# The last unit's columns in three pieces instead of two, with the masked offset added to the residual ahead of its end

## The chip, the cores and the metric

The kernel runs on one core of a Trainium2 chip. The metric is the device time of one execution in microseconds (us), as a median of several runs. TensorE is called PE below, VectorE DVE, ScalarE ACT, GpSimd POOL, SyncE SP.

## What is computed

For each of 32 batches b, `x[b]` is a 128 x 2048 matrix (float32). A small network on `cond_128` gives eight attention weights per batch; they mix eight 128 x 128 matrices into `agg_w[b]` and eight bias rows into `agg_b[b]`. The rest is

```
h   = agg_w[b] @ x[b] + agg_b[b]                     # 128 x 2048
hits = softmax(h @ centroids.T * 10) > 0.01
query_sel = any hit of the row;  cluster_sel = any hit of the cluster
dense = h @ weight.T + bias                          # weight 2048 x 2048
out = x + where(query_sel & cluster_sel[assignments], dense, 0)
```

The kernel reorders the product: it makes `z = x[b] @ weight.T` first and mixes it with `agg_w[b]` afterwards, so `dense = agg_w[b] @ z + agg_b[b] * rowsum(weight) + bias`. The part `agg_b * rowsum + bias` is called the offset.

## The kernel before

Inputs and weights are split in 1024 x 1024 quarters, and seven products by Strassen's scheme (seven "phases" of 16 "units", `STEPS` = 112) stand for eight. A unit makes a 128 x 1024 product over `KH` = 8 blocks `kt` of the inner dimension. Every float32 operand is split into a rounded part (`hi`) and a rest (`lo`) in fp32r, and each product is three matmuls: hi by hi, hi by lo, lo by hi. One matmul writes at most 512 columns, one bank of PSUM (`BANK`). `z_ps` is a ring of three accumulators of two banks each; `e_ps` is a fourth pair of banks.

A unit of a finishing phase goes through this chain:

1. PE: 24 matmuls per 512 columns into `z_ps` (L1250).
2. DVE adds the partial result that was read back into `c_buf` (`combine`, L883).
3. ACT rounds it to `z_hi` (L746), DVE makes the rest `z_lo` (`split_block`, L892).
4. PE mixes it with `agg` (`mix`, L1215): three matmuls per 512 columns into `e_ps`.
5. DVE makes the offset in `temp` (`make_offset`, L905), adds `e_ps` (`add_dense`, L911), multiplies by the two masks (`mask_dense`, L919), and adds the result to `fin`, which holds the loaded residual `x` (`add_residual`, L927).
6. POOL issues the store of `fin` to `out` (`store_fin`, L660). SP issues all loads.

`STREAM` is the list of (unit, kt, banks) that PE walks, one entry after the other. Dictionaries of positions in it (`COMBINE_AT`, `Z_LO_AT`, `MIX_AT`, `FINISH_AT`, `FIN_LOAD_AT`) tell each engine at which entry it writes which step into its queue. Each engine runs its queue in order and waits on semaphores; the positions set the order in a queue and no times. The finished blocks are numbered f = 0 to 63; the last is `FINAL` = 63, the unit before it `FINAL - 1`.

The last unit (`LAST`) is treated apart. Its stream entries go through the 512 columns of bank 0 first and then through those of bank 1, 24 matmuls each. DVE, ACT and PE handle each half in instructions of their own: `combine_half` (L935), the ACT cast (L829), `split_half` (L940), `mix` of one bank, `add_half` (L947), `mask_half` (L954), `residual_half` (L962). DVE's queue after the stream is written out by hand at L1146 to L1159, with the steps of `FINAL - 1` in between. PE mixes half 0 ahead of the last three matmuls of half 1 (L1301), and half 1 after everything else (L1304). Two stores of 256 KB each are issued by POOL (L689), which then waits for their landing (L693).

Of the kernel before, what the change touches and what calls it, by code (L numbers as in the profile page):

```python
# [222 lines left out]
def adaln_ffn_kernel(nc, x, xT, w, w_rows, cent, small_in, wk_T, ffn_bias, assignments, out):  # L223
# [9 lines left out]
    with ExitStack() as ctx, ExitStack() as early:  # L233
# [249 lines left out]


# [157 lines left out]

        @block.gpsimd
        def _(pool):
# [40 lines left out]
            a, e = columns_of(FINAL)  # L685
            slot = FINAL % FIN_RING
            for c in range(2):
                pool.wait_ge(fin_ready, FINAL + 1 + c)
                nc.gpsimd.dma_start(out[batch_of(FINAL), :, a + c * BANK:a + (c + 1) * BANK],  # L689
                             fin[:, slot, BANKS[c]]).then_inc(fin_out[slot], 16)  # L690
            for slot in range(FIN_RING):
                stores = len(range(slot, FINAL + 1, FIN_RING)) + (slot == FINAL % FIN_RING)
                pool.wait_ge(fin_out[slot], 16 * stores)  # L693

        @block.scalar
        def _(act):
# [128 lines left out]
            for c in range(2):  # L825
# [3 lines left out]
                nc.scalar.copy(z_hi[:, BANKS[c]], c_buf[:, FINAL_SLOT, BANKS[c]]).then_inc(z_hi_ready, 1)  # L829

        @block.vector
        def _(dve):
# [110 lines left out]
            def add_half(c):
                t = temp[:, FINAL % 2, BANKS[c]]
                dve.wait_ge(offset_ready, FINAL + 1)
                dve.wait_ge(dense_made, FINAL + 1 + c)
                nc.vector.tensor_tensor(t, t, e_ps[:, c, :], ALU.add).then_inc(dense_drained, 1)  # L947
# [410 lines left out]
```

## Time and profile before

| | us |
|---|---|
| median of 3 runs (lowest, highest) | 1429.38 (1429.19, 1430.3) |
| the profiled execution, its own time | 1434.05 |
| its span in the trace | 1432.2 |
| PE busy in the span | 1401.8 (98%) |
| DVE busy | 1089.6 (76%) |
| ACT busy | 395.7 (28%) |
| POOL busy | 87.5 (6%) |

The trace covers 1432.2 of the profiled execution's 1434.05 us; the other 1.85 us lie around it. All positions below are microseconds from the start of the span. A matmul's duration contains filling and draining the array, so successive matmuls overlap; the time that one takes in a stream is the distance from its start to the next start.

### The profile page before, as it was taken

How to read it: one execution, taken by the hardware profiler on the slowest of the kernel's cores; microseconds unless marked ns; L12 is line 12 of the kernel's file. 1: busy time of each engine (PE TensorE's matmuls, PEld its weight loads, DVE VectorE, ACT ScalarE, POOL GpSimd, SP SyncE). 2: the span in 40 equal slices, each digit the busy share in tenths (PEclk: the TensorE clock that was granted, in tenths of full speed). 3: DMA queues.
4: the chain of work that ended last, by engine and by line, in shares of the span. 5: the costliest groups of instructions: out<-in, count | busy, mean ns of one | idle time of the engine just before them, and what ended most of it. 6: DMA issues, size and time to landing. Idle time of an engine off the chain costs nothing.

```text
span 1432.2 us, 16739 instructions
## 1 busy us (share of the span) xinstructions
PE 1401.8 (98%) x6420; PEld 1160.0 (81%) x6420; DVE 1089.6 (76%) x1148; ACT 395.7 (28%) x500; POOL 87.5 (6%) x173
## 2 busy tenths in 40 slices
PE   6999999999999999999999999999999999999997
PEld 5888888888888788888888878888778888788886
DVE  6886778676765988889879886355488898997776
ACT  5445544564333112222112221010221222211110
POOL 0000000000000000000000001001000000000000
PEclk9999999999999999999999999999999999999998
DMA  8457745656428779879988988999887775887541
GB/s 293 171 198 248 255 143 182 247 204 216 170 87 331 274 275 349 300 285 344 324 291 311 350 296 317 303 358 336 296 311 268 273 276 196 303 302 257 201 143 74
DMA packets 112464, 370.92 MB, mean 259 GB/s; under 512 B 12528, under 2 KB 24960, under 8 KB 112384
## 3 DMA queue, kind: packets, MB, share of 16 engines
q1 hardware_dynamic: 89328, 285.95, 56.5%
q0 software_dynamic: 23056, 83.90, 15.4%
q8 instruction: 51, 0.84, 0.2%
q14 instruction: 29, 0.24, 0.1%
HBM read 281.70 MB, written 88.09 MB: 258 GB/s over the span
## 4 chain that ended last, share of the span: by engine, by line
PE 86%; DVE 6%; DMA 4%; issue 2%; ACT 1%; SPq 0%; POOL 0%; DVEq 0%; ACTq 0%; POOLq 0%
PE z_ps L1250 75%; PE e_ps L1215 6%; PE e_ps L1174 4%; DMA w_raw<-in_w 3%; DVE w_lo L871 1%; DVE w_raw L866 1%; DMA partial_n<-c_buf 1%; DVE c_buf L883 1%; DMA x_raw<-in_xT 1%; DVE temp L919 1%; DVE temp L911 1%; DVE z_lo L892 1%; DVE x_lo L859 0%; DVE x_raw L841 0%; PE e_ps L1191 0%
## 5 line engine op out<-in xcount | busy, mean ns | idle before, releaser
L1250 PE MATMUL z_ps<-w_hi,x_hi 128*128 128x512 f32 x1792 | 560.6, 393 | 15.2 <-ACT w_hi L721 8.7
L1250 PE MATMUL z_ps<-w_lo,x_hi 128*128 128x512 f32 x1792 | 556.2, 391 | 2.1 <-DVE w_lo L871 2.1
L1250 PE MATMUL z_ps<-w_hi,x_lo 128*128 128x512 f32 x1792 | 555.2, 390 | 0.0
L1250 PEld LDWEIGHTS z_ps<-w_lo,x_hi 128*128 128x128 f32 x1792 | 337.2, 188 | 75.2 <-DVE w_lo L871 3.7
L1250 PEld LDWEIGHTS z_ps<-w_hi,x_hi 128*128 128x128 f32 x1792 | 329.7, 189 | 82.0 <-issue 10.8
L1250 PEld LDWEIGHTS z_ps<-w_hi,x_lo 128*128 128x128 f32 x1792 | 337.4, 188 | 71.4
L707 ACT CAST x_hi<-x_raw 128x1024 fp32r<-128x1024 f32 x80 | 84.2, 1052 | 576.0 <-PE z_ps L1250 549.6
L883 DVE TENSOR_TENSOR c_buf<-c_buf,z_ps 128x1024 f32<-128x1024 f32 x95 | 114.5, 1218 | 81.3 <-PE z_ps L1250 80.2
L911 DVE TENSOR_TENSOR temp<-temp,e_ps 128x1024 f32<-128x1024 f32 x63 | 76.8, 1218 | 75.1 <-PE e_ps L1215 74.9
L721 ACT CAST w_hi<-w_raw 128x1024 fp32r<-128x1024 f32 x56 | 58.6, 1050 | 178.8 <-DVE w_raw L866 142.2
L859 DVE TENSOR_TENSOR x_lo<-x_raw,x_hi 128x1024 fp32r<-128x1024 f32 x80 | 97.5, 1219 | 4.1 <-ACT x_hi L707 4.1
L1215 PE MATMUL e_ps<-z_hi,agg 128*128 128x512 f32 x256 | 92.2, 400 | 5.8 <-DVE z_lo L892 3.7
L871 DVE TENSOR_TENSOR w_lo<-w_raw,w_hi 128x1024 fp32r<-128x1024 f32 x56 | 68.4, 1222 | 34.2 <-ACT w_hi L721 34.1
L919 DVE SCALAR_TENSOR_TENSOR temp<-temp,query_sel,row_mask 128x1024 f32<-128x1024 f32 x63 | 80.9, 1285 | 2.2
L972 DVE TENSOR_TENSOR dx_lo<-x_raw,dx_hi 128x1024 fp32r<-128x1024 f32 x64 | 78.0, 1220 | 5.9 <-ACT dx_hi L759 5.9
L746 ACT CAST z_hi<-c_buf 128x1024 fp32r<-128x1024 f32 x63 | 66.2, 1051 | 58.0 <-DVE c_buf L883 41.1
L905 DVE SCALAR_TENSOR_TENSOR temp<-rb,agg_b 128x1024 f32<-128x1024 f32 x64 | 81.7, 1278 | 0.0
L892 DVE TENSOR_TENSOR z_lo<-c_buf,z_hi 128x1024 fp32r<-128x1024 f32 x63 | 77.0, 1222 | 4.9 <-ACT z_hi L746 4.9
L759 ACT CAST dx_hi<-x_raw 128x1024 fp32r<-128x1024 f32 x64 | 67.3, 1051 | 48.5 <-PE e_ps L1174 45.8
L927 DVE TENSOR_TENSOR fin<-fin,temp 128x1024 f32<-128x1024 f32 x63 | 77.2, 1225 | 2.2
L859 DVE TENSOR_TENSOR x_lo<-c_buf,x_hi 128x1024 fp32r<-128x1024 f32 x31 | 37.9, 1223 | 51.1 <-ACT x_hi L707 51.1
L866 DVE TENSOR_TENSOR w_raw<-w_raw 128x1024 f32<-128x1024 f32 x40 | 48.8, 1220 | 25.8 <-DMA w_raw<-in_w 25.8
(109 smaller groups left out, 936.7 us busy)
## 6 DMA issues: line engine op xcount, KB each, us to landing
x_raw<-in_xT SPq DMA_DIRECT2D x190, 512.0 KB, 6.5
w_raw<-in_w SPq DMA_DIRECT2D x96, 512.0 KB, 5.9
c_buf<-partial_m SPq DMA_DIRECT2D x64, 512.0 KB, 5.1
fin<-in_x SPq DMA_DIRECT2D x64, 512.0 KB, 5.4
out<-fin POOLq DMA_DIRECT2D x63, 512.0 KB, 4.9
partial_m<-c_buf POOLq DMA_DIRECT2D x32, 512.0 KB, 2.9
w_raw<-in_w_rows SPq DMA_DIRECT2D x32, 512.0 KB, 4.6
partial_n<-c_buf POOLq DMA_DIRECT2D x32, 512.0 KB, 6.8
```

The lines of the kernel that those rows point to most:

```text
L707: nc.scalar.copy(x_hi[:, n % S_RING, :], x_of(n)).then_inc(x_hi_ready, 1)
L859: nc.vector.tensor_tensor(x_lo[:, n % S_RING, :], x_of(n), x_hi[:, n % S_RING, :].bitcast(F32), ALU.subtract).then_inc(x_lo_ready, 1)
L871: nc.vector.tensor_tensor(w_lo[:, j % W_RING, :], raw_of((ph, kt, 0)), w_hi[:, j % W_RING, :].bitcast(F32), ALU.subtract).then_inc(w_lo_re ...
L883: made = nc.vector.tensor_tensor(got, got, z_of(n)[:, :, :], ALU.add)
L892: nc.vector.tensor_tensor(z_lo[:, :], c_buf[:, PLAN[n, 0][0], :], z_hi[:, :].bitcast(F32), ALU.subtract).then_inc(z_lo_ready, 1)
L905: nc.vector.scalar_tensor_tensor(out=temp[:, f % 2, :], in0=rb[:, 0, :], scalar=agg_b[:, b:b + 1], in1=rb[:, 1, :], op0=ALU.mult, op1=ALU. ...
L911: nc.vector.tensor_tensor(two(temp[:, f % 2, :]), two(temp[:, f % 2, :]), e_ps[:, :, :], ALU.add).then_inc(dense_drained, 1)
L919: nc.vector.scalar_tensor_tensor(out=temp[:, f % 2, :], in0=temp[:, f % 2, :], scalar=query_sel[:, b:b + 1], in1=row_mask[:, a:e], op0=ALU ...
L927: nc.vector.tensor_tensor(fin[:, slot, :], fin[:, slot, :], temp[:, f % 2, :], ALU.add).then_inc(fin_ready, 1)
L972: nc.vector.tensor_tensor(to, of.rearrange("p b (k t) -> p b k t", k=CHUNK), hi, ALU.subtract).then_inc(dx_lo_ready, 1)
L1215: last = nc.tensor.matmul(e_ps[:, c, :], agg[:, slot, wt, :], zt[:, BANKS[c]], start=(i == 0), stop=(i == 2))
L1250: last = nc.tensor.matmul(z_of(n)[:, c, :], xt[:, s, kt * P:(kt + 1) * P], wt[:, j % W_RING, c * BANK:(c + 1) * BANK], start=(kt == 0 and ...
```

## The change

The columns of the last unit are cut as `PIECES` = 0 to 512, 512 to 768, 768 to 1024. The third piece gets an accumulator of its own: its `z` goes to bank 0 of `z_ps0` (the accumulator of unit `LAST - 2`), its mixed result to bank 1 of the same; pieces 0 and 1 use the two banks of `z_ps2` and of `e_ps`. PE mixes piece 0 after 9 of the 24 matmuls of piece 2 have been issued, and pieces 1 and 2 after the stream.

DVE makes the offset of `FINAL` ahead of `split_block(FINAL - 1)`, and a new step `begin_final` behind it multiplies this offset by the masks and adds it to `fin`, over all 1024 columns. At the end of each piece only two instructions are left, `mask_piece` (which reads the mixed result from PSUM, masks it and writes it to `temp`) and `finish_piece` (which adds `temp` to `fin`), where each half had three. The offset of `FINAL - 1` is made one unit earlier, too.

The three last stores are issued by SP in place of POOL, which only waits for the earlier ones. Two entries of `FIN_LOAD_AT` have other positions; the order in SP's queue stays as it was.

```diff
+PIECES = [(0, 512), (512, 768), (768, 1024)]
@@ make_stream
-                stream += [(n, kt, (c,)) for c in range(2) for kt in range(KH)]
+                stream += [(n, kt, (c,)) for c in range(len(PIECES)) for kt in range(KH)]
...
+FIN_LOAD_AT[END[LAST - 3] + 8] = FIN_LOAD_AT.pop(END[LAST - 2] + 4)
+FIN_LOAD_AT[END[LAST - 2] + 8] = FIN_LOAD_AT.pop(END[LAST - 1] + 4)
...
+        def piece_z(c):
+            return z_of(LAST)[:, c, 0:PIECES[c][1] - PIECES[c][0]] if c < 2 else z_of(LAST - 2)[:, 0, 0:BANK // 2]
+        def piece_e(c):
+            return e_ps[:, c, 0:PIECES[c][1] - PIECES[c][0]] if c < 2 else z_of(LAST - 2)[:, 1, 0:BANK // 2]
@@ sync
+            for c, (first, end) in enumerate(PIECES):
+                sp.wait_ge(fin_ready, FINAL + 1 + c)
+                sp.dma_start(out[batch_of(FINAL), :, a + first:a + end], fin[:, slot, piece(c)]).then_inc(pieces_out, 16)
+            sp.wait_ge(pieces_out, 16 * len(PIECES))
@@ gpsimd
-            for c in range(2):
-                pool.wait_ge(fin_ready, FINAL + 1 + c)
-                nc.gpsimd.dma_start(out[batch_of(FINAL), :, a + c * BANK:a + (c + 1) * BANK],
-                             fin[:, slot, BANKS[c]]).then_inc(fin_out[slot], 16)
@@ vector
+            def begin_final():
+                ...
+                nc.vector.scalar_tensor_tensor(out=t, in0=t, scalar=query_sel[:, b:b + 1], in1=row_mask[:, a:e],
+                                               op0=ALU.mult, op1=ALU.mult).then_inc(begin_masked, 1)
+                dve.wait_ge(begin_masked, 1)
+                dve.wait_ge(fin_in[slot], landed(FINAL, FIN_RING))
+                nc.vector.tensor_tensor(fin[:, slot, :], fin[:, slot, :], t, ALU.add).then_inc(fin_begun, 1)
...
-                    split_block(place(Z_LO_AT[at]))
-                    make_offset(place(Z_LO_AT[at]))
+                    f = place(Z_LO_AT[at])
+                    if f == FINAL - 1:
+                        make_offset(FINAL)
+                        split_block(f)
+                        begin_final()
+                    else:
+                        split_block(f)
+                        make_offset(f)
+                    if f == FINAL - 2:
+                        make_offset(FINAL - 1)
...
+            def mix_piece(c):
+                slot = FINAL % AGG_RING
+                pe.wait_ge(z_lo_ready, FINAL + 1 + c)
+                ...
+                for i, (wt, zt) in enumerate(((0, z_hi), (0, z_lo), (1, z_hi))):
+                    last = nc.tensor.matmul(piece_e(c), agg[:, slot, wt, :], zt[:, piece(c)], start=(i == 0), stop=(i == 2))
@@ tensor
-                if at == END[LAST] - 1:
-                    pe.wait_ge(z_lo_ready, FINAL + 1)
-                    mix(FINAL, (0,), dense_made)
-            pe.wait_ge(z_lo_ready, FINAL + 2)
-            mix(FINAL, (1,), dense_made)
+                if at == BEGIN[LAST] + 18:
+                    mix_piece(0)
+            mix_piece(1)
+            mix_piece(2)
```

In the lists of instructions, line numbers of the changed kernel are its own: L903, L912, L925, L931, L939 and L947 there are L883, L892, L905, L911, L919 and L927 of the kernel before. DVE's queue where the last unit begins, before:

```order
L883 TENSOR_TENSOR c_buf<-c_buf,z_ps 128x1024
L892 TENSOR_TENSOR z_lo<-c_buf,z_hi 128x1024
L905 SCALAR_TENSOR_TENSOR temp<-rb,agg_b 128x1024 x2
L935 TENSOR_TENSOR c_buf<-c_buf,z_ps 128x512
L911 TENSOR_TENSOR temp<-temp,e_ps 128x1024
```

And the same place in the changed kernel, where L958 and L962 are `begin_final` and L968 is `combine_piece`:

```order
L903 TENSOR_TENSOR c_buf<-c_buf,z_ps 128x1024
L925 SCALAR_TENSOR_TENSOR temp<-rb,agg_b 128x1024
L912 TENSOR_TENSOR z_lo<-c_buf,z_hi 128x1024
L958 SCALAR_TENSOR_TENSOR temp<-temp,query_sel,row_mask 128x1024
L962 TENSOR_TENSOR fin<-fin,temp 128x1024
L931 TENSOR_TENSOR temp<-temp,e_ps 128x1024
L968 TENSOR_TENSOR c_buf<-c_buf,z_ps 128x512
```

One offset has gone to the unit before, the other stands ahead of the split, two whole-width instructions are new, and the add of `e_ps` for `FINAL - 1` now stands ahead of the first combine of the last unit.

The end of DVE's queue before, from the last whole-width instruction (the residual add of `FINAL - 1`):

```order
L927 TENSOR_TENSOR fin<-fin,temp 128x1024
L947 TENSOR_TENSOR temp<-temp,e_ps 128x512
L935 TENSOR_TENSOR c_buf<-c_buf,z_ps 128x512
L954 SCALAR_TENSOR_TENSOR temp<-temp,query_sel,row_mask 128x512
L940 TENSOR_TENSOR z_lo<-c_buf,z_hi 128x512
L962 TENSOR_TENSOR fin<-fin,temp 128x512
L947 TENSOR_TENSOR temp<-temp,e_ps 128x512
L954 SCALAR_TENSOR_TENSOR temp<-temp,query_sel,row_mask 128x512
L962 TENSOR_TENSOR fin<-fin,temp 128x512
```

And in the changed kernel (L968 combine, L973 split, L983 mask, L990 finish):

```order
L947 TENSOR_TENSOR fin<-fin,temp 128x1024
L968 TENSOR_TENSOR c_buf<-c_buf,z_ps 128x256
L983 SCALAR_TENSOR_TENSOR temp<-e_ps,query_sel,row_mask 128x512
L973 TENSOR_TENSOR z_lo<-c_buf,z_hi 128x256
L968 TENSOR_TENSOR c_buf<-c_buf,z_ps 128x256
L990 TENSOR_TENSOR fin<-fin,temp 128x512
L973 TENSOR_TENSOR z_lo<-c_buf,z_hi 128x256
L983 SCALAR_TENSOR_TENSOR temp<-e_ps,query_sel,row_mask 128x256
L990 TENSOR_TENSOR fin<-fin,temp 128x256
L983 SCALAR_TENSOR_TENSOR temp<-z_ps,query_sel,row_mask 128x256
L990 TENSOR_TENSOR fin<-fin,temp 128x256
```

The second half's column range is handled in two lots of 256, and the instruction that added `e_ps` to `temp` is gone from both ends.

The end of PE's queue before (L1250 makes `z`, L1215 mixes; the number behind `z_ps` is the accumulator):

```order
L1215 MATMUL e_ps<-z_hi,agg 128x512
L1215 MATMUL e_ps<-z_lo,agg 128x512
L1215 MATMUL e_ps<-z_hi,agg 128x512
L1250 MATMUL z_ps2<-w_hi,x_hi 128x512
L1250 MATMUL z_ps2<-w_lo,x_hi 128x512
L1250 MATMUL z_ps2<-w_hi,x_lo 128x512
L1215 MATMUL e_ps<-z_hi,agg 128x512
L1215 MATMUL e_ps<-z_lo,agg 128x512
L1215 MATMUL e_ps<-z_hi,agg 128x512
```

And in the changed kernel (L1299 makes `z`, L1262 mixes):

```order
L1299 MATMUL z_ps0<-w_hi,x_hi 128x256
L1299 MATMUL z_ps0<-w_lo,x_hi 128x256
L1299 MATMUL z_ps0<-w_hi,x_lo 128x256
L1262 MATMUL e_ps<-z_hi,agg 128x256
L1262 MATMUL e_ps<-z_lo,agg 128x256
L1262 MATMUL e_ps<-z_hi,agg 128x256
L1262 MATMUL z_ps0<-z_hi,agg 128x256
L1262 MATMUL z_ps0<-z_lo,agg 128x256
L1262 MATMUL z_ps0<-z_hi,agg 128x256
```

The mix of piece 0 has moved 15 matmuls ahead of the stream's end, and two mixes of 256 columns stand where one of 512 stood.

## Rows read from the trace of the kernel before

**Rows 1.** The chain that ended last, shares of the span by engine.

```profile
PE 86%; DVE 6%; DMA 4%; issue 2%; ACT 1%; SPq 0%; POOL 0%; DVEq 0%; ACTq 0%; POOLq 0%
```

**Rows 2.** Timeline, PE: start, duration, engine, line, output and inputs, count.

```profile
1415.90 0.39 PE L1250 MATMUL z_ps<-w_hi,x_lo 128*128 128x512 f32 x1
1416.13 0.40 PE L1250 MATMUL z_ps<-w_hi,x_hi 128*128 128x512 f32 x1
...
1422.06 0.39 PE L1250 MATMUL z_ps<-w_hi,x_lo 128*128 128x512 f32 x1
1424.61 0.63 PE L1215 MATMUL e_ps<-z_hi,agg 128*128 128x512 f32 x1 [2.16 <-DVE z_lo L940]
...
1425.46 0.63 PE L1215 MATMUL e_ps<-z_hi,agg 128*128 128x512 f32 x1
```

**Rows 3.** Timeline, DVE, ACT and POOL, in the last unit (brackets: idle before, and its releaser).

```profile
1410.73 1.05 ACT L746 CAST z_hi<-c_buf 128x1024 fp32r<-128x1024 f32 x1 [11.26 <-DVE c_buf L883]
...
1412.95 2.47 DVE L905 SCALAR_TENSOR_TENSOR temp<-rb,agg_b 128x1024 f32<-128x1024 f32 x2
...
1416.33 0.69 DVE L935 TENSOR_TENSOR c_buf<-c_buf,z_ps 128x512 f32<-128x512 f32 x1 [0.90 <-PE z_ps L1250]
...
1416.93 1.21 DVE L911 TENSOR_TENSOR temp<-temp,e_ps 128x1024 f32<-128x1024 f32 x1
...
1422.49 0.69 DVE L935 TENSOR_TENSOR c_buf<-c_buf,z_ps 128x512 f32<-128x512 f32 x1
...
1423.21 0.62 ACT L829 CAST z_hi<-c_buf 128x512 fp32r<-128x512 f32 x1 [5.53 <-DVE c_buf L935]
1423.86 0.69 DVE L940 TENSOR_TENSOR z_lo<-c_buf,z_hi 128x512 fp32r<-128x512 f32 x1
...
1426.92 0.75 DVE L954 SCALAR_TENSOR_TENSOR temp<-temp,query_sel,row_mask 128x512 f32<-128x512 f32 x1
1427.70 0.69 DVE L962 TENSOR_TENSOR fin<-fin,temp 128x512 f32<-128x512 f32 x1
1428.91 0.54 POOL L689 DMA_DIRECT2D out<-fin  x1 [2.92 <-DVE fin L962]
```

**Rows 4.** One line, the stores L689: issue to landing, and below the end of POOL's program.

```profile
DMA to landing us min/median/max: 2.6/2.6/2.6
...
L233 POOLq COMPARE_BRANCH  x1: 33/33/33, 1431.5 to 1431.5; - x1
```

**Rows 5.** Timeline, PE, the first of eight matmuls of 256 columns, and the next of 512.

```profile
62.48 0.28 PE L1174 MATMUL e_ps<-dx_hi,c_w 128*128 128x256 f32 x1
...
63.44 0.39 PE L1250 MATMUL z_ps<-w_hi,x_hi 128*128 128x512 f32 x1
```

**Rows 6.** Single lines with 256 columns or their loads: ns min, median, max.

```profile
L1174 PEld LDWEIGHTS e_ps<-dx_hi,c_w x256: 186/192/192, 32.0 to 418.3; 128*128 128x128 f32 x128
...
L977 DVE TENSOR_TENSOR dt_lo<-e_ps,dt_hi x16: 416/424/425, 47.4 to 419.3; 128x256 fp32r<-128x256 f32 x16
...
L765 ACT CAST dt_hi<-e_ps x16: 372/372/374, 47.0 to 418.9; 128x256 fp32r<-128x256 f32 x16
```

**Rows 7.** DMA issues from 1395 to 1410 us: the last residual load.

```profile
fin<-in_x SPq DMA_DIRECT2D x1, 512.0 KB, 3.5
```

**Rows 8.** Stretches: length, PE, PEld, DVE, ACT, POOL busy, granted PE clock, DMA share.

```profile
62.00:75.00 13.00, 13.00 (x74) 11.33 (x73) 11.30 (x19) 3.39 (x4) 0.53 (x1) 1.00 0.34 135
...
1422.45:1424.60 2.15, 0.00 (x0) 0.00 (x0) 2.13 (x5) 0.62 (x1) 0.00 (x0) 1.00 0.62 248
1424.60:1426.10 1.50, 1.48 (x3) 0.66 (x3) 0.55 (x1) 0.00 (x0) 0.54 (x1) 0.57 0.00 0
```

**Rows 9.** Timeline of one SP store and its producer; landing times of that line (L617).

```profile
422.39 0.29 DVE L1036 TENSOR_TENSOR agg<-agg_w,agg 128x128 fp32r<-128x128 f32 x1
...
422.71 0.33 SPq L617 DMA_DIRECT2D agg_all<-agg  x1
...
DMA to landing us min/median/max: 1.7/2.1/6.2
```

More of the change, by code:

```diff
@@ L823, in _ @@
                     nc.scalar.copy(row_turned[:, :], turned_ps).then_inc(row_turned_ready, 1)
-            for c in range(2):
+            for c in range(len(PIECES)):
                 act.wait_ge(block_ready, FINAL + 1 + c)
@@ L939, in split_half @@
                 dve.wait_ge(z_hi_ready, FINAL + 1 + c)
-                nc.vector.tensor_tensor(z_lo[:, BANKS[c]], c_buf[:, FINAL_SLOT, BANKS[c]], z_hi[:, BANKS[c]].bitcast(F32),
+                nc.vector.tensor_tensor(z_lo[:, piece(c)], c_buf[:, FINAL_SLOT, piece(c)], z_hi[:, piece(c)].bitcast(F32),
                                         ALU.subtract).then_inc(z_lo_ready, 1)
[L943 to L947, printed above, removed]
@@ L958, in residual_half, with finish_piece @@
-            def residual_half(c):
+                first, end = PIECES[c]
+                dve.wait_ge(dense_made, FINAL + 1 + c)
+                dve.wait_ge(fin_begun, 1)
+                nc.vector.scalar_tensor_tensor(out=temp[:, FINAL % 2, piece(c)], in0=piece_e(c),
+                                               scalar=query_sel[:, b:b + 1], in1=row_mask[:, a + first:a + end],
+                                               op0=ALU.mult, op1=ALU.mult).then_inc(masked_ready, 1)
+            def finish_piece(c):
@@ L959, in residual_half @@
                 slot = FINAL % FIN_RING
                 dve.wait_ge(masked_ready, FINAL + 1 + c)
-                dve.wait_ge(fin_in[slot], landed(FINAL, FIN_RING))
-                nc.vector.tensor_tensor(fin[:, slot, BANKS[c]], fin[:, slot, BANKS[c]], temp[:, FINAL % 2, BANKS[c]],
+                nc.vector.tensor_tensor(fin[:, slot, piece(c)], fin[:, slot, piece(c)], temp[:, FINAL % 2, piece(c)],
                                         ALU.add).then_inc(fin_ready, 1)
@@ L1145, in _ @@
                         nc.vector.tensor_copy(row_mask[:, a:a + BANK], z_of(f"mask{half}")[:, c, :]).then_inc(mask_ready, 1)
[L1146 to L1147 removed]
             add_dense(FINAL - 1)
[L1149 removed]
+            combine_piece(0)
             mask_dense(FINAL - 1)
+            split_piece(0)
             add_residual(FINAL - 1)
[L1152 to L1159 removed]
+            combine_piece(1)
+            mask_piece(0)
+            split_piece(1)
+            combine_piece(2)
+            finish_piece(0)
+            split_piece(2)
+            mask_piece(1)
+            finish_piece(1)
+            mask_piece(2)
+            finish_piece(2)
         @block.tensor
@@ L1203, in mix_dots, with mix @@
                 last.then_inc(scores_made, 1)
-            def mix(f, banks, signal):
+            def mix(f):
                 slot = f % AGG_RING
@@ L1212, in mix @@
                     pe.wait_ge(sel_ready, 1)
-                for c in banks:
+                for c in range(2):
                     for i, (wt, zt) in enumerate(((0, z_hi), (0, z_lo), (1, z_hi))):
@@ L1239, in _ @@
                     pe.wait_ge(w_lo_ready, j + 1)
+                if n == LAST and kt == 0 and banks == (2,):
+                    pe.wait_ge(block_ready, place(LAST - 2) + 1)
                 for i, (xt, wt) in enumerate(((x_hi, w_hi), (x_hi, w_lo), (x_lo, w_hi))):
```

61 lines of the change are left out of this document (30 added, 31 removed).

## The prediction

> **What bounds the kernel now.** I read the chain that ended last first: 86% of the span is PE, 6% DVE [rows 1]. PE streams nearly without a gap up to the last matmul of the last unit, so nothing that other engines gain before that point moves the time. What is left is the end, in the timeline of the last 20 us. PE's last `z` matmul starts at 1422.06 and ends at 1422.45 [rows 2]. From there everything runs in series on 512 columns: combine 1422.49, ACT cast 1423.21, split 1423.86 [rows 3], mix 1424.61 with its end at 1425.46 + 0.63 = 1426.09 [rows 2], then three DVE instructions whose last ends at 1427.70 + 0.69 = 1428.39, and the store from POOL at 1428.91 [rows 3], landed 2.6 us later at 1431.51, where POOL wakes [rows 4]. 0.67 us of closing work end the span at 1432.18. In short: 5.94 us from PE's end to the last sum, 3.12 from there to the landing, 0.67 to close. The change works on the first two, and lengthens PE's part a little.
>
> **PE's last unit.** Up to the end of piece 0 nothing differs: 24 matmuls of 512 columns, the last at 1415.90, the next at 1416.13 [rows 2]. The other 24 of 512 columns become 48 of 256. The trace has such matmuls: eight of them take 63.44 - 62.48 = 0.96 us, 0.120 each [rows 5], against 0.23 for 512 columns. So pieces 1 and 2 take 48 x 0.120 = 5.76 us and the mix of piece 0 3 x 0.23 = 0.69. Piece 1 ends at 1416.13 + 24 x 0.12 = 1419.01, nine matmuls later is 1420.09, mix 0 runs to 1420.78, and the fifteenth matmul after it starts at 1420.78 + 14 x 0.12 = 1422.46 and ends 0.28 later [rows 5], at 1422.74. Before it was 1422.45: **a loss of 0.29**.
>
> This holds if weight loads stay hidden. A load's own duration is 0.19 us [rows 6], longer than 0.120, and yet the eight matmuls of L1174, each with a load of its own, started 0.120 apart: loads overlap each other and the matmuls there. The Trainium skill, "TensorE: Matmul & The Clock Gate", section "The mechanism", says that a weight load overlaps matmuls in flight only when it goes to another row group of the array. Every load here covers all 128 rows, so by that rule each load would stand between two matmuls; the distance in rows 5 speaks against it. It is kept as a rival below.
>
> **The steps ahead of piece 0 on DVE.** The extra offset moves to a pause. What stands in DVE's queue ahead of `FINAL - 1`'s add is now: combine, offset, split, and the two instructions of `begin_final`. ACT's cast ends at 1410.73 + 1.05 = 1411.78 [rows 3]; by then DVE has done combine and offset, so the split starts at the same time as before and its reader, PE, has no new wait. Split to 1413.0, masked offset 1.28, add to `fin` 1.22 (whole-width durations from the 1412.95 and 1416.93 rows [rows 3], 2.47 being two of 1.28 that overlap by 0.09): 1415.5. The residual that this add needs was issued at about 1400.2 and landed 3.5 us later [rows 7], some ten us early; SP's load order is unchanged. The mix of `FINAL - 1` ends near 1415.6, so its add runs 1415.7 to 1416.9, and the first combine, queued behind it now, starts at about 1416.85, where it was 1416.33 [rows 3]. Half a microsecond late: piece 0's z_lo is then ready at about 1419.35 (mask of `FINAL - 1` from 1417.45, split at 1418.65 for 0.69). PE asks for it at 1420.09, so 0.7 us of cover hide it, and the cost is nothing. If that cover were gone, every further 0.1 us would be 0.1 on the end.
>
> **From PE's end to the last sum.** Prices for 256 columns: DVE add or subtract 0.42, ACT cast from PSUM 0.37 [rows 6]. The cast here reads SBUF; 1.05 for 1024 and 0.62 for 512 columns [rows 3] extrapolate to 0.41, which I take (bounds 0.37 and 0.62). No row shows a masking instruction of 256 columns: it lies between 0.42 and the 0.75 of 512 columns [rows 3]. 512 columns cost 0.06 more than an add of the same width, so I take 0.48. Gaps between engines are 0.02 to 0.06 in rows 3, DVE instructions that don't depend on each other start 0.08 before the other's end.
> Combine 2: 1422.78 to 1423.20. Cast: to 1423.63. DVE meanwhile does `finish_piece(0)`, 512 columns, 1423.12 to 1423.80, so the split of piece 2 starts at 1423.73, 0.1 later than it could, and ends at 1424.15. PE starts mix 2 at 1424.21: 2 x 0.12 + 0.28 = 0.52, end at 1424.73. `mask_piece(1)` and `finish_piece(1)` (0.48 and 0.42) run beside that and free DVE at about 1424.92. Mask 2: to 1425.40. Finish 2: 1425.43 to 1425.85. That is 3.11 us after PE's end in place of 5.94: **a gain of 2.83**. Of it about 1.3 is half-width in five steps (4 x 0.27 and 0.21), 0.7 the add that is gone, the rest the mix, shorter and at full clock.
> The mix's clock: before, PE had been idle for 2.16 us, and the mix ran at a granted clock of 0.57 on average, mostly the lower level, 1.2 GHz [rows 8], at 0.425 a matmul [rows 2]. In the changed kernel PE is busy until 1423.1 (mix 1 needs no wait), idles 1.1 us, and is done by 1424.7, so I take the full clock. At the lower one mix 2 takes 2 x 0.21 + 0.41, 0.3 more, of which 0.2 reach the end.
>
> **The store.** POOL started 1428.91 - 1428.39 = 0.52 after the last sum and landed 2.6 later: 3.12. SP's store L617 (128 KB, as the last piece is) starts at 422.71, 0.03 after its producer's end at 422.68, and such stores land after 1.7 us at least, 2.1 in the median and 6.2 at most, most of them beside other traffic [rows 9]. At the end there is none but the two pieces before, issued about 2.0 and 0.85 us earlier. I take 1.7, the row without neighbours, and 0.03: 1.73 against 3.12, **a gain of 1.39**; with the median 0.99.
> The Trainium skill, "DMA: Bandwidth & Descriptors", section "Latency and other measured facts", gives first bytes at about 0.6 us from a store of SP's kind and 1 us from GpSimd's, with most of the fixed cost in the write's confirmation, which both share. By that page the saving would be 0.4 for the queue and 0.3 for the bytes, an estimate of 1.9 us to landing, and the end 0.2 later than mine.
>
> **Sum.** -0.29 + 2.83 + 1.39 = 3.93 us. The span would be 1432.18 - 3.93 = 1428.25, the profiled execution 1434.05 - 3.9 = 1430.1, and the median, which lies 4.7 below the profiled execution, **1429.38 - 3.9 = 1425.5 us**. A measurement of this kernel tells 0.2%, 2.9 us, from no change, so the threshold is 1426.5, and one microsecond of error would take the gain below it. One part of it may be absent from the unprofiled runs: if the mix of the kernel before ran at full clock there, 0.63 of the gain goes, and the time is 1426.1. With the cast at 0.62, the mask at 0.75 and the median landing as well, some 0.2 + 0.3 + 0.4 are lost: 1426.4. The lower end: execution spread (1429.19 is the fastest of three) and a landing nearer 1.4, 1424.8.
>
> **The rivals.**
> *SP stores no faster than POOL.* For it: L617's landings spread up to 6.2 us [rows 9], and the wait for the data to be confirmed may be what both share. Against it: the minimum, 0.9 below POOL's 2.6. Then only 1.39 is missing: 1426.8. 10%.
> *DVE is late for piece 0.* The two whole-width instructions in front use up the cover of 0.7 us. It decides if the first combine starts after 1417.5, from a slip of 0.7 against my schedule; PE then waits at mix 0. A slip of 1.7 costs 1.0: 1426.5. 5%.
> *Weight loads bound the narrow matmuls.* If each needed its load's 0.19 us for itself [rows 6], 48 of them cost 48 x 0.068 = 3.3 more: 1428.8, no difference to be told. Against it rows 5. 4%.
> *The narrow matmuls are slower than before altogether.* If load and matmul are strictly one after the other, each takes 0.19 + 0.12 = 0.31, and 48 x 0.19 = 9.0 are added on PE's path: 1434.5, slower than before. It decides from 0.120 + 3.9/48 = 0.20 us a matmul. It is what the rule of the Trainium skill, "TensorE: Matmul & The Clock Gate", section "The mechanism", would make of this kernel. For it: the stationary operand changes every one or two matmuls in both places, but L1174's is the same for two in a row. Against it: 0.120 in rows 5, with the clock at 1.00 [rows 8]. 2%.
>
> **How the numbers follow.** Forecast 1425.5 with 77%, of which nearly all lies under 1426.5; rivals 10, 5, 4 and 2%, and 2% for what I don't see. Faster by over 0.2%: 0.77 less 0.02, and half of the second rival, 0.78. Slower: the last rival and half of the rest, 0.03. Within: 0.19. The range reaches from 1424.8 over the first two rivals to 1427.0.
>
> **What would show it.** In the changed profile: matmuls of 256 columns 0.12 apart and PE's last `z` matmul ending within 0.1 of 1422.7 (relative to the start of the last unit, 13.5 us); no idle time of PE before mix 0; mix 2 at full clock after an idle time of about 1.1; 3.1 us from PE's end to the last sum; SP's issue within 0.1 of it and a landing in under 2.1. Wrong would be: a distance near 0.19 or 0.31, a landing of 2.6 or more, or DVE's first combine later than 1.2 us after piece 0.

## The result, and the profile after

| | before | after |
|---|---|---|
| median, us (runs) | 1429.32 (22) | 1426.57 (22) |
| lowest to highest | 1425.86 to 1433.87 | 1423.77 to 1430.15 |
| profiled execution: time, span | 1434.05, 1432.2 | 1427.11, 1425.3 |
| ratio after / before, 95% interval | | 0.9978 (0.9971 to 0.9986) |

The changed kernel is 0.22% faster, 2.75 us by the medians and 2.0 to 4.1 by the interval, against a forecast of 1425.5 in a range of 1424.8 to 1427.0. The spans of the two profiled executions differ by 6.9 us, far more than that. To see what belongs to the change, everything below is counted from the first matmul of the last unit, 1409.27 us before and 1406.48 after: up to there both kernels issue nearly the same instructions (two moved offsets and two moved load positions excepted). The 2.8 us between these two numbers are scatter: the second traces of the two kernels have 1405.30 and 1404.27 there (last section).

The profile page of the changed kernel, its span and the chain that ended last by engine, which answer to [rows 1]:

```profile
span 1425.3 us, 16803 instructions
PE 87%; DVE 6%; DMA 4%; issue 2%; ACT 1%; SPq 0%; DVEq 0%; ACTq 0%
```

The timeline of PE in the last unit, in answer to [rows 2]. Matmuls of 256 columns are 0.12 us apart, piece 1 follows piece 0 without a gap, the mix of piece 0 waits for nothing, and the last mix follows 1.10 us of idle time (the number in brackets, with the instruction that ended the wait):

```profile
1413.11 0.39 PE L1299 MATMUL z_ps<-w_hi,x_lo 128*128 128x512 f32 x1
1413.34 0.28 PE L1299 MATMUL z_ps<-w_hi,x_hi 128*128 128x256 f32 x1
1413.45 0.28 PE L1299 MATMUL z_ps<-w_lo,x_hi 128*128 128x256 f32 x1
...
1417.29 0.40 PE L1262 MATMUL e_ps<-z_hi,agg 128*128 128x512 f32 x1
...
1419.65 0.28 PE L1299 MATMUL z_ps<-w_hi,x_lo 128*128 128x256 f32 x1
...
1421.38 0.38 PE L1262 MATMUL z_ps<-z_hi,agg 128*128 128x256 f32 x1 [1.10 <-DVE z_lo L973]
1421.61 0.28 PE L1262 MATMUL z_ps<-z_lo,agg 128*128 128x256 f32 x1
1421.72 0.28 PE L1262 MATMUL z_ps<-z_hi,agg 128*128 128x256 f32 x1
```

The timeline of DVE, in answer to [rows 3]. The first combine is the 1414.05 row; the last piece runs from 1419.97 to 1422.61 + 0.42 = 1423.03:

```profile
1414.05 0.68 DVE L968 TENSOR_TENSOR c_buf<-c_buf,z_ps 128x512 f32<-128x512 f32 x1
...
1415.85 0.68 DVE L973 TENSOR_TENSOR z_lo<-c_buf,z_hi 128x512 fp32r<-128x512 f32 x1
...
1419.97 0.42 DVE L968 TENSOR_TENSOR c_buf<-c_buf,z_ps 128x256 f32<-128x256 f32 x1 [0.70 <-PE z_ps L1299]
1420.31 0.69 DVE L990 TENSOR_TENSOR fin<-fin,temp 128x512 f32<-128x512 f32 x1
1420.91 0.42 DVE L973 TENSOR_TENSOR z_lo<-c_buf,z_hi 128x256 fp32r<-128x256 f32 x1
1421.24 0.48 DVE L983 SCALAR_TENSOR_TENSOR temp<-e_ps,query_sel,row_mask 128x256 f32<-128x256 f32 x1
...
1422.10 0.48 DVE L983 SCALAR_TENSOR_TENSOR temp<-z_ps,query_sel,row_mask 128x256 f32<-128x256 f32 x1
1422.61 0.42 DVE L990 TENSOR_TENSOR fin<-fin,temp 128x256 f32<-128x256 f32 x1
```

The last stores, which answer to [rows 4] and [rows 9]. First SP's timeline (SPq is the DMA queue of SyncE), the pieces 1 and 2, the second issued at 1422.21 + 1.19 - 0.33 = 1423.07:

```profile
1422.21 1.19 SPq L666 DMA_DIRECT2D out<-fin  x2
```

then the view of their one line, whose landing times cover the three of them:

```profile
DMA to landing us min/median/max: 1.8/1.9/2.3
```

and the end of SP's program:

```profile
L239 SPq COMPARE_BRANCH  x1: 33/33/33, 1424.9 to 1424.9; - x1
```

### The profile page after: what moved, and what is told of

Same layout as the page of the kernel before. It is cut to its first block, busy times and chain, and to the rows that moved or that the text cites. A ratio compares the mean times of both kernels' runs of the same rounds, so it can differ in the third digit from the quotient of the medians.

```text
span 1425.3 us, 16803 instructions
## 1 busy us (share of the span) xinstructions
PE 1400.2 (98%) x6447; PEld 1160.4 (81%) x6447; DVE 1090.9 (77%) x1152; ACT 395.9 (28%) x501; POOL 86.6 (6%) x171
## 4 chain that ended last, share of the span: by engine, by line
PE 87%; DVE 6%; DMA 4%; issue 2%; ACT 1%; SPq 0%; DVEq 0%; ACTq 0%
PE z_ps L1299 76%; PE e_ps L1252 6%; PE e_ps L1211 4%; DMA w_raw<-in_w 3%; DVE w_lo L891 1%; DVE w_raw L886 1%; DVE c_buf L903 1%; DMA x_raw<-in_xT 1%; DMA partial_n<-c_buf 1%; DVE temp L939 1%; DVE temp L931 1%; DVE z_lo L912 1%; PE e_ps L1228 0%; DVE x_lo L879 0%; DVE x_raw L861 0%
## 5 line engine op out<-in xcount | busy, mean ns | idle before, releaser
L1299 PE MATMUL z_ps<-w_hi,x_hi 128*128 128x512 f32 (+1 forms) x1800 | 561.4, 392 | 13.9 <-ACT w_hi L741 8.4
L1299 PE MATMUL z_ps<-w_lo,x_hi 128*128 128x512 f32 (+1 forms) x1800 | 556.8, 389 | 2.1 <-DVE w_lo L891 2.1
L1299 PE MATMUL z_ps<-w_hi,x_lo 128*128 128x512 f32 (+1 forms) x1800 | 556.2, 389 | 0.0
L1299 PEld LDWEIGHTS z_ps<-w_lo,x_hi 128*128 128x128 f32 x1800 | 338.4, 188 | 74.8 <-DVE w_lo L891 3.7
L1299 PEld LDWEIGHTS z_ps<-w_hi,x_lo 128*128 128x128 f32 x1800 | 338.6, 188 | 71.0
L1299 PEld LDWEIGHTS z_ps<-w_hi,x_hi 128*128 128x128 f32 x1800 | 331.0, 189 | 80.2 <-issue 10.4
L903 DVE TENSOR_TENSOR c_buf<-c_buf,z_ps 128x1024 f32<-128x1024 f32 x95 | 114.4, 1218 | 80.4 <-PE z_ps L1299 79.3
L931 DVE TENSOR_TENSOR temp<-temp,e_ps 128x1024 f32<-128x1024 f32 x63 | 76.8, 1218 | 73.6 <-PE e_ps L1252 73.4
L939 DVE SCALAR_TENSOR_TENSOR temp<-temp,query_sel,row_mask 128x1024 f32<-128x1024 f32 x63 | 80.9, 1285 | 2.2
L925 DVE SCALAR_TENSOR_TENSOR temp<-rb,agg_b 128x1024 f32<-128x1024 f32 x64 | 81.7, 1278 | 0.0
L912 DVE TENSOR_TENSOR z_lo<-c_buf,z_hi 128x1024 fp32r<-128x1024 f32 x63 | 76.9, 1221 | 3.8 <-ACT z_hi L766 3.8
L947 DVE TENSOR_TENSOR fin<-fin,temp 128x1024 f32<-128x1024 f32 x63 | 77.2, 1225 | 2.2
```

Of the source, the lines that this page charges most:

```text
L903: made = nc.vector.tensor_tensor(got, got, z_of(n)[:, :, :], ALU.add)
L912: nc.vector.tensor_tensor(z_lo[:, :], c_buf[:, PLAN[n, 0][0], :], z_hi[:, :].bitcast(F32), ALU.subtract).then_inc(z_lo_ready, 1)
L925: nc.vector.scalar_tensor_tensor(out=temp[:, f % 2, :], in0=rb[:, 0, :], scalar=agg_b[:, b:b + 1], in1=rb[:, 1, :], op0=ALU.mult, op1=ALU. ...
L931: nc.vector.tensor_tensor(two(temp[:, f % 2, :]), two(temp[:, f % 2, :]), e_ps[:, :, :], ALU.add).then_inc(dense_drained, 1)
L939: nc.vector.scalar_tensor_tensor(out=temp[:, f % 2, :], in0=temp[:, f % 2, :], scalar=query_sel[:, b:b + 1], in1=row_mask[:, a:e], op0=ALU ...
L947: nc.vector.tensor_tensor(fin[:, slot, :], fin[:, slot, :], temp[:, f % 2, :], ALU.add).then_inc(fin_ready, 1)
```

## The experiments

The columns of this table count from the start of the last unit to the end of PE's last `z` matmul, to the end of its last mix, to the last sum on DVE, and to the end of the span; then the start itself, and the ratio to the kernel before where it was timed. The end of the span is that of the last instruction, to 0.01 us. The expectations reckon with spans rounded to 0.1 us, so their ends differ from this column by up to 0.05 (22.93 for 22.91, 18.82 for 18.81, 18.68 for 18.72). The end of `z` of the run with fillers is left out, since the fillers follow it directly. The row of the reordered version has the first of its two traces, and the ratio of the run that was timed.

| kernel | z | mix | sum | end | start | ratio (95%) |
|---|---|---|---|---|---|---|
| before | 13.18 | 16.82 | 19.12 | 22.91 | 1409.27 | |
| before, second trace | 13.18 | 16.30 | 18.60 | 22.39 | 1405.30 | |
| changed | 13.45 | 15.52 | 16.55 | 18.81 | 1406.48 | 0.9978 (0.9971 to 0.9986) |
| changed, again | 13.45 | 15.52 | 16.55 | 18.81 | 1404.27 | 0.9970 (0.9959 to 0.9981) |
| SP stores alone | 13.18 | 16.63 | 18.94 | 21.64 | 1404.00 | 0.9993 (0.9985 to 1.0002) |
| changed, POOL stores | 13.45 | 15.52 | 16.56 | 19.87 | 1406.57 | 0.9980 (0.9971 to 0.9990) |
| changed, two halves | 13.18 | 16.31 | 17.82 | 20.52 | 1405.58 | 0.9986 (0.9974 to 0.9998) |
| early offset alone | 13.18 | 16.98 | 18.50 | 22.35 | 1404.90 | 0.9999 (0.9990 to 1.0007) |
| before with fillers | | 16.30 | 18.60 | 22.39 | 1403.42 | 0.9992 (0.9983 to 1.0001) |
| DVE 1.1 us late | 13.99 | 16.06 | 17.09 | 19.35 | 1404.26 | |
| pieces 320, 192 | 13.89 | 15.83 | 16.68 | 18.85 | 1404.41 | 0.9972 (0.9962 to 0.9981) |
| pieces 384, 128 | 14.51 | 16.54 | 17.26 | 19.32 | 1407.99 | 0.9973 (0.9961 to 0.9986) |
| DVE reordered | 13.45 | 15.48 | 16.46 | 18.72 | 1405.72 | 0.9974 (0.9960 to 0.9987) |

My theory was that the gain is the local sum of the prediction, whole, and that the median's 2.75 is that sum blurred by scatter. The rival was that more than one microsecond of it is absent from most executions.

**The changed kernel again** (no edit), and **the kernel before again**:

> The changed kernel once more, against the kernel before on the same chip. Its trace shows 18.82 us from the start of the last unit to the end of the span where the kernel before has 22.91, a gain of 4.1; the median fell by 2.75. Theory A (the gain is whole, executions scatter by some us in the part ahead of the last unit): 2.9 to 5.2 us faster here, and 18.8 again from the last unit's start. Theory B (1.2 us are lost in most executions, by a last mix of the kernel before that usually runs at full clock, or by a longer part ahead of the last unit): 2.0 to 2.9 us faster.

> The kernel before once more, for a second trace. Theory A (only the clock of the last mix differs between executions in the end): 22.3 (full clock) to 22.95 us (lower level) from the last unit's start to the end. Rival (the first trace had an unusually long end): under 22.0. The last unit begins anywhere from 1403 to 1410 us in either case.

The changed kernel's end took 18.81 us, as in the first trace, and the median fell by 4.2 us (1430.04 to 1425.82), the ratio's interval reaching from 2.7 to 5.9 us. The kernel before has an end that does vary: 22.39 in its second trace, with its last mix at full clock throughout, against 22.91. PE's timeline of the second trace, where the distances are 0.34 and 0.24 and [rows 2] has 0.42:

```profile
1420.63 0.50 PE L1215 MATMUL e_ps<-z_hi,agg 128*128 128x512 f32 x1 [2.16 <-DVE z_lo L940]
1420.97 0.40 PE L1215 MATMUL e_ps<-z_lo,agg 128*128 128x512 f32 x1
1421.21 0.39 PE L1215 MATMUL e_ps<-z_hi,agg 128*128 128x512 f32 x1
```

So the local gain is 3.6 us (22.39 - 18.81) where the kernel before keeps its clock and 4.1 (22.91 - 18.81) where it loses it. Both medians agree with either, the first by its interval only (2.0 to 4.1). Theory A holds in the main, and the part of B that names the clock holds too, with 0.5 us.

**The stores.** SP's stores alone, in the kernel before:

```diff
-            for c in range(2):
-                pool.wait_ge(fin_ready, FINAL + 1 + c)
-                nc.gpsimd.dma_start(...).then_inc(fin_out[slot], 16)
+            for c in range(2):
+                sp.wait_ge(fin_ready, FINAL + 1 + c)
+                sp.dma_start(...).then_inc(pieces_out, 16)
```

> The kernel before, only its two last stores of 256 KB issued by SyncE. Theory A prices the store at 1.39: the issue 0.03 us after the last sum in place of 0.52, and for 256 KB a landing of about 1.9 in place of 2.6, so 21.7 us from the last unit's start in place of 22.91 (1.2 less). Rival (the write's confirmation is shared, only the queue's 0.4 is saved): 22.0 to 22.5.

And the reverse edit in the changed kernel:

> The changed kernel with its three stores issued by GpSimd again. Theory A: the last sum at 16.55 us after the last unit's start as in the changed kernel, the issue 0.3 to 0.5 later and 2.3 to 2.6 to landing, 20.1 to 20.4 us from the last unit's start to the end (1.3 to 1.6 more than 18.82). Rival (the store gives only 0.4): 19.2 to 19.4.

From the last sum to the end it is 3.79 us before, 2.70 with SP's stores of 256 KB, 3.31 with POOL's of 128 KB, and 2.26 as changed. The engine is worth 1.09 on the larger store and 1.05 on the smaller, and the smaller store by itself 0.48 from POOL and 0.44 from SP. The engine's part has three terms, and not the two that I had priced:

| last store | last sum to issue | issue to landing | landing to end |
|---|---|---|---|
| POOL, 256 KB (before) | 0.52 | 2.55 | 0.72 |
| SP, 256 KB | 0.03 | 2.27 | 0.40 |
| POOL, 128 KB | 0.31 | 2.12 | 0.88 |
| SP, 128 KB (changed) | 0.03 | 1.83 | 0.40 |

The landing alone differs by 0.28 between the engines; the rest is the wait before the issue and the closing work after the landing. SP's stores alone ended at 21.64 for an expected 21.7, and by luck: SP's 256 KB landed after 2.27 us where I had expected 1.9, while the closing work was shorter and the last mix ran partly at full clock, so that its last sum came 0.18 earlier (18.94 for 19.12). The reverse edit missed theory A: 19.87 for 20.1 to 20.4, 1.06 more than as changed where I had expected 1.3 to 1.6, as POOL's 128 KB landed after 2.12 us and not 2.3 to 2.6. From POOL, in the changed kernel, the last two stores read, in POOL's timeline,

```profile
1422.77 1.21 POOL L709 DMA_DIRECT2D out<-fin  x2 [0.85 <-DVE fin L990]
```

and the landing times of their line

```profile
DMA to landing us min/median/max: 2.1/2.1/2.6
```

The rival of a gain of only 0.4 falls, in both directions. The whole-run ratio of SP's stores alone can't be told from 1, so this part of the gain stands in the traces and not in a median.

**The pieces.** The changed kernel with halves:

```diff
-PIECES = [(0, 512), (512, 768), (768, 1024)]
+PIECES = [(0, 512), (512, 1024)]
```

with the mix of piece 0 at `END[LAST] - 1` and DVE's queue cut to the two pieces. 

> The changed kernel with two pieces of 512 columns in place of three; the early masked offset and SyncE's stores stay. Theory A: PE ends 0.29 earlier, five steps on 512 columns in place of 256 cost 1.3 more, the mix 0.3 more at full clock and 0.9 more at the lower one, its idle time is 2.2 us as before: 20.2 (full clock) to 20.9 us (lower) from the last unit's start to the end, against 18.82. Rival (the early offset and the stores carry all, pieces nothing): 18.8 to 19.2.

The same with POOL's stores, which leaves the early offset alone:

> Of the change only the early masked offset: two pieces of 512 columns, stores from GpSimd. With SyncE's stores this gave 20.52 us from the last unit's start to the end. Theory A (parts add): the last sum at 17.8 as there, then GpSimd's 1.0 to 1.4 more, 21.5 to 21.9, so 1.0 to 1.4 under the 22.93 of the kernel before, of which 0.73 are the add of the mixed result that is gone, and up to 0.6 the clock of the last mix. Rival (the offset instructions only move and the end keeps its length): 22.5 to 22.9.

With halves the last sum is at 17.82 against 16.55: three pieces are worth 1.27 there and 1.7 at the end (20.52 against 18.81), since the last store is smaller too. The rival falls, but theory A's 20.2 at full clock was 0.3 too low: it priced the end of the smaller store at nothing, and that is 0.44. The early offset alone leaves 18.50, and 22.35 at the end, a miss against theory A's 21.5 to 21.9. The two kernels have the same instructions up to the last sum, so the 0.68 between 17.82 and 18.50 is none of the edit; without it the end would be at 21.7. The stretches of their last mix show what it is; PE's granted clock is the number after POOL's:

```profile
1420.90:1421.90 1.00, 0.98 (x3) 0.49 (x3) 0.56 (x1) 0.00 (x0) 0.00 (x0) 1.00 0.00 0
```

in the run with SP's stores, and in the one with POOL's:

```profile
1420.20:1421.90 1.70, 1.65 (x3) 0.83 (x3) 0.58 (x1) 0.00 (x0) 0.55 (x1) 0.50 0.00 0
```

After 2.16 us of idle time the clock had fallen in one execution and stayed up in the other. These two ran on different chips, but the chip alone doesn't settle it: SP's stores alone ran on the chip of the first, with the same idle time, and there the second and third of the three matmuls were already slower (rows of 0.53 and 0.63 us, for 0.40 in the first). Compared at full clock, the early offset brings the last sum from 18.60 to 17.82, 0.78.

**The idle time and the clock.** Eight matmuls fill TensorE's idle time in the kernel before:

```diff
+            for i in range(8):
+                nc.tensor.matmul(z_of(LAST - 2)[:, 0, :], x_hi[:, LAST % S_RING, 0:P], w_hi[:, 0, 0:BANK], start=True, stop=True)
             pe.wait_ge(z_lo_ready, FINAL + 2)
             mix(FINAL, (1,), dense_made)
```

> The kernel before with eight matmuls of 512 columns more, into a bank that nobody reads any more, in TensorE's idle time ahead of its last mix; they add work and change no result. Theory A (the idle time costs the clock): they take 1.8 of the 2.16 us, the mix's three matmuls follow 0.23 us apart and not 0.425, and the end comes 0.6 earlier: 22.3 us from the last unit's start against 22.93. Rival (the longer distance comes from the first mix of a cold queue or from waiting data, not from the clock): 22.9.

```profile
1416.43 1.98 PE L1305 MATMUL z_ps<-w_hi,x_hi 128*128 128x512 f32 x8
1418.76 0.50 PE L1215 MATMUL e_ps<-z_hi,agg 128*128 128x512 f32 x1 [0.35 <-DVE z_lo L940]
1419.09 0.39 PE L1215 MATMUL e_ps<-z_lo,agg 128*128 128x512 f32 x1
1419.32 0.40 PE L1215 MATMUL e_ps<-z_hi,agg 128*128 128x512 f32 x1
```

This is PE's timeline of that run: 22.39 at the end, 0.52 under the first trace of the kernel before. But the second trace of the kernel before reached 22.39 without fillers. So this one run agrees with the theory and doesn't decide it: fillers would only matter in executions in which the clock falls. The better evidence for what the clock costs are the two runs with halves above (0.68) and the two traces of the kernel before (0.52). At full clock, too, the first matmul after such idle time is 0.1 us further from the next one: 0.33 here and 0.34 in the second trace of the kernel before, in place of 0.23, and 0.23 in the changed kernel, in place of 0.12.

**The cover of piece 0.** The cover is the time from piece 0's `z_lo` being ready to PE asking for it. One whole-width DVE instruction more ahead of the first combine:

```diff
             add_dense(FINAL - 1)
+            nc.vector.tensor_tensor(rb[:, 0, :], rb[:, 0, :], rb[:, 1, :], ALU.add).then_inc(rb_idle, 1)
             combine_piece(0)
```

> The changed kernel with one whole-width VectorE instruction more (1.14 us, its result is not used by anything later) ahead of the first combine of the last unit. Theory A (piece 0 has 0.76 us of cover: its rest is ready at 10.05 us after the last unit's start, TensorE asks for it at 10.81): TensorE waits 0.4 ahead of mix 0 and the end comes 0.4 later, 19.2 us from the last unit's start to the end. Rival (VectorE's queue is itself the bound of the end, every added instruction counts in full): 19.9 or more.

The combine came 1.13 us later, PE idled ahead of mix 0, and the end came 0.54 later:

```profile
1415.50 0.50 PE L1264 MATMUL e_ps<-z_hi,agg 128*128 128x512 f32 x1 [0.27 <-DVE z_lo L974]
```

That is 1.13 less the cover, of which 0.70 can be used (0.76 less the 0.06 from DVE's end to PE's start), and the 0.1 of a first matmul after idle time. The expectation of 0.4 lacked that last 0.1. The rival of a DVE queue that counts in full would have cost 1.1; it falls.

**Where a narrower last piece stops paying.** `PIECES` of 512, 320, 192 and of 512, 384, 128, both with the slices of `piece_z` and `piece_e` to match, and with DVE's queue in another order:

```diff
             split_piece(1)
-            combine_piece(2)
             finish_piece(0)
-            split_piece(2)
+            combine_piece(2)
             mask_piece(1)
+            split_piece(2)
             finish_piece(1)
```

> The changed kernel with pieces of 512, 320 and 192 columns, and in VectorE's queue the finish of piece 0 ahead of the last combine and the mask of piece 1 ahead of the last split. Theory A (the end is a chain of six steps by columns of the last piece, 0.053 us per 50 columns each): PE 0.1 longer, five steps on 192 in place of 256 columns save 0.3, the split starts 0.05 earlier, the mix 0.08: 18.4 to 18.5 us from the last unit's start against 18.82. Rival (matmuls under 256 columns are bound by their weight load of 0.19 us, 24 of them): 20.0 or more.

> The same with pieces of 512, 384 and 128 columns. Theory A: five steps save 0.65, the mix 0.15, PE's streams of 384 and 128 columns take 0.17 and 0.08 a matmul, 0.3 more together: 18.2 to 18.4 us from the last unit's start. Rival (weight loads bound a matmul of 128 columns at 0.19): 24 x 0.11 = 2.6 more, 20.8 or more.

Both expectations were missed, in the same direction: 18.85 for 18.4 to 18.5 and 19.32 for 18.2 to 18.4. `z` ends at 13.89 and 14.51 where 256 columns end at 13.45, so 0.44 and 1.06 later and not 0.1 and 0.3. PE's timeline shows why, with 192 columns:

```profile
1416.80 0.27 PE L1299 MATMUL z_ps<-w_hi,x_hi 128*128 128x192 f32 x1
1416.91 0.27 PE L1299 MATMUL z_ps<-w_lo,x_hi 128*128 128x192 f32 x1
```

and with 128:

```profile
1421.67 0.28 PE L1299 MATMUL z_ps<-w_hi,x_hi 128*128 128x128 f32 x1
1421.78 0.28 PE L1299 MATMUL z_ps<-w_lo,x_hi 128*128 128x128 f32 x1
```

The distance is 0.111 us for both, twelve matmuls in 1.34 us. Single ones vary around it, and the one right behind a wider matmul is nearer to its successor (0.088 and 0.060). The weight loads (PEld) start just as far apart. Their timeline, with 192 columns:

```profile
1416.60 0.19 PEld L1299 LDWEIGHTS z_ps<-w_hi,x_lo 128*128 128x128 f32 x1
1416.71 0.19 PEld L1299 LDWEIGHTS z_ps<-w_hi,x_hi 128*128 128x128 f32 x1
1416.82 0.19 PEld L1299 LDWEIGHTS z_ps<-w_lo,x_hi 128*128 128x128 f32 x1
```

So under 256 columns a matmul with its load gets hardly cheaper, 0.111 for 0.120, while piece 1 grows: its matmuls stand 0.147 apart at 320 columns and 0.173 at 384. The steps on DVE and ACT did shrink as expected (0.35 and 0.28 for an add in place of 0.42): from the end of `z` to the last sum it is 2.79 and 2.75, against 3.01 in the same order with 256 columns (next run), and the smaller store gives another 0.1 and 0.2. What they gave was lost on PE. The strong rival, 0.19 a matmul, falls. A weaker form of it fits: a distance that is the same for 192 and 128 columns, and that the loads keep too. That it is the load which sets it, and no other cost of each matmul, isn't shown.

The order of DVE's queue alone, with 256 columns:

> The changed kernel (512, 256, 256 columns) with only VectorE's queue in the order of the run with 320 and 192 columns: the finish of piece 0 ahead of the last combine, the mask of piece 1 ahead of the last split. Theory A (VectorE idles 0.7 us there, so both fit): the split of piece 2 starts 0.05 earlier, 18.75 to 18.8 us from the last unit's start to the end, against 18.82. Rival (the finish of 0.69 us delays the last combine): 18.9 to 19.0.

```profile
1418.43 0.69 DVE L990 TENSOR_TENSOR fin<-fin,temp 128x512 f32<-128x512 f32 x1
1419.21 0.42 DVE L968 TENSOR_TENSOR c_buf<-c_buf,z_ps 128x256 f32<-128x256 f32 x1
1419.57 0.48 DVE L983 SCALAR_TENSOR_TENSOR temp<-e_ps,query_sel,row_mask 128x256 f32<-128x256 f32 x1
1420.10 0.42 DVE L973 TENSOR_TENSOR z_lo<-c_buf,z_hi 128x256 fp32r<-128x256 f32 x1
...
1421.24 0.48 DVE L983 SCALAR_TENSOR_TENSOR temp<-z_ps,query_sel,row_mask 128x256 f32<-128x256 f32 x1 [0.38 <-PE z_ps L1262]
```

DVE's timeline of that run: the finish of piece 0 fits ahead of the combine, which starts at 1419.21 - 1405.72 = 13.49 as before (1419.97 - 1406.48). The split starts 0.05 earlier, and the last mask now waits for PE (0.38) where it stood behind DVE's own queue. The end is at 18.72, 0.09 earlier, a little more than the 0.02 to 0.07 expected. It is the fastest end of all, and was timed:

> The reordered version (512, 256, 256 columns, finish of piece 0 ahead of the last combine, mask of piece 1 ahead of the last split), timed. Its end took 18.68 us where the kernel before takes 22.4 (last mix at full clock) or 22.93 (lower level). Theory A: 3.7 to 4.3 us faster than the kernel before in the median, give or take 1 us of scatter from the part ahead of the last unit, which reads 1403.4 to 1409.3 us in the traces so far. Rival (part of the local gain does not reach the unprofiled executions): under 2.7 us.

It took 1426.30 against 1430.56, 4.3 us less, with an interval of 1.9 to 5.7 us that doesn't exclude the rival. Its second trace has the end at 18.72 again. That it beats the changed kernel by 0.09 stands in the traces alone; the medians can't tell them apart.

## Why the prediction was right, and where it was not

- **What bounds the kernel, and where the gain is.** Right. Ahead of the last unit the traces of both kernels scatter alike (last section), and the gain stands in the last unit and behind it.
- **PE's part, a loss of 0.29.** 13.45 for 13.47 forecast, a loss of 0.27. Weight loads stayed hidden, as [rows 5] said, and the strictly serial rival is out. The rule of the Trainium skill, "TensorE: Matmul & The Clock Gate", section "The mechanism", would have had the loads between the matmuls; by that rule, the trace does not agree, with 0.120 us from one to the next. The same section has a load pulled ahead also when it goes to the background weight buffer; with that case the trace agrees.
- **DVE ahead of piece 0.** The first combine was forecast 7.58 after the last unit's start and came at 7.57. The cover forecast at 0.7 measured 0.76, and the run with DVE late showed that the end moves beyond it.
- **PE's end to the last sum.** Forecast 3.11, measured 3.10 (16.55 - 13.45). The prices 0.41 (cast), 0.42 and 0.48 are the trace's. One term was off: the last mix took 0.62 and not 0.52, its first matmul being 0.23 from the second; DVE was late there anyway, so 0.1 cost little. The last sum was put at 16.58 and came at 16.55.
- **The store.** The sum was nearly right, 1.53 for 1.39, and by luck. Issue and landing took 1.86 for 1.73 forecast, so they gave 1.21 (3.07 less 1.86; the forecast took 2.6 for POOL's 2.55) and not 1.39: 1.83 to landing and not 1.7, a minimum of which no row said that it was without neighbours (the store at 422.71 itself took 2.1). The closing work was put at no gain and gave 0.32 (0.72 to 0.40), since it is shorter behind an SP store. My text credited SP with all of the gain; of 1.53, 1.05 is SP and 0.48 the smaller transfer. The Trainium skill, "DMA: Bandwidth & Descriptors", section "Latency and other measured facts", led to an estimate of 1.9 us to landing; by that estimate, the trace agrees, with 1.83. Of its 0.4 between the two kinds of store the landing shows 0.28.
- **The sum.** Local gain 3.93 forecast, 4.10 in the profiled executions. The median fell by 2.75, from 1429.32 to 1426.57, and the forecast was 1.1 us below that. The step that was too high is the one from the profiled execution to the median: I took the trace's last mix at the lower clock as the usual case and put the other one as a lesser case (1426.1). That lesser case lies 0.5 below the measured median. Two traces of the kernel before, and two kernels with the same stretch, show both happening; the local gain is then 3.6 to 4.1. What remains between 3.6 and 2.75 is inside the interval, and the other two comparisons lie above (4.2, and 4.3 for the reordered version). How often the clock falls there in unprofiled executions stays open. A slip without weight: the rival of SP stores no faster adds up to 1426.9, where I wrote 1426.8.
- **The parts,** at full clock of the last mix: early offset 0.78 (18.60 to 17.82), three pieces 1.27 (17.82 to 16.55), smaller store 0.48 and SP 1.05 (3.79 to 3.31 to 2.26): 3.58 = 22.39 - 18.81.

## What to carry to other kernels

Where one engine is busy to the end, the last item's chain of dependent steps is what is left: cut its last piece down until the busy engine's instructions stop getting cheaper (here at 256 columns, 0.120 us where 192 and 128 took 0.111), move what doesn't depend on the last result ahead of it, and give the last transfer to the engine that issues and lands it sooner. Count such an edit from the start of the stage that it touches, in a trace of each kernel: here that number repeated to 0.01 us in the changed kernel, while whole executions scattered by several. Before a stall's price goes into a sum, look at a second execution: the clock after it differed from one to the next.
